# A selective scan with tiles of 32 channels by 4 states, its convolution read from PSUM, and the gate product on POOL

**Profiler page.** One profiled execution on the slowest core, in us unless ns is written; L12 is line 12 of the kernel. 1 busy time (PEld: TensorE's weight loads), 2 busy tenths in 40 slices (PEclk: granted clock), 3 DMA queues, 4 the chain that ended last, 5 costly groups with the idle time before them and its releaser, 6 DMA issues. The chain is left out here.

```text
span 2640.6 us, 18367 instructions
## 1 busy us (share of the span) xinstructions
PE 2156.2 (82%) x5632; PEld 888.4 (34%) x5636; DVE 1769.5 (67%) x1854; ACT 803.6 (30%) x1214; POOL 897.1 (34%) x479
## 2 busy tenths in 40 slices
PE   6556678878868878887887876779899999889999
PEld 2111333332333332332333222234344444333443
DVE  2288697698689679679779769753338999833000
ACT  2344334334333433433433333321330000301211
POOL 0355345535535534644553554623000000600000
PEclk8767779979979878988987886889999999999999
DMA  3597878878888796897788888933100000566321
GB/s 114 152 237 196 233 189 224 227 202 221 234 207 212 216 237 183 225 238 199 215 232 196 211 228 202 260 95 108 40 0 0 0 0 0 215 248 241 119 80 56
DMA packets 150840, 441.74 MB, mean 167 GB/s; under 512 B 18193, under 2 KB 29897, under 8 KB 146146
## 3 DMA queue, kind: packets, MB, share of 16 engines
q1 hardware_dynamic: 146434, 416.58, 58.7%
q10 hardware_dynamic: 2304, 16.78, 1.5%
q0 software_dynamic: 2016, 7.34, 0.7%
HBM read 399.48 MB, written 41.16 MB: 167 GB/s over the span
## 5 line engine op out<-in xcount | busy, mean ns | idle before, releaser
L366 POOL TENSOR_TENSOR hs<-du_rep,b_rep 128x1024 f32<-128x1024 f32 x256 | 609.9, 2385 | 691.5 <-DMA du_rep<-du_d 410.8
L816 DVE TENSOR_TENSOR_SCAN hs<-ps,hs 128x512 f32<-128x512 f32 x512 | 605.0, 1209 | 214.7 <-ACT ps L406 205.2
L406 ACT ACTIVATE ps<-d_rep,a_rep 128x512 f32<-128x512 f32 x512 | 347.4, 687 | 486.3 <-DVE hs L816 285.9
L575 PE MATMUL ps<-mx,wud 128*128 128x512 f32 x512 | 282.2, 679 | 104.6 <-DMA wud<-in_wud_dram 53.2
L575 PE MATMUL ps<-hs,sel 128*32 128x512 f32 x1024 | 176.0, 767 | 167.8 <-DVE hs L824 167.8
L824 DVE TENSOR_TENSOR hs<-hs,ps 128x1024 f32<-128x1024 f32 x256 | 308.3, 1204 | 0.0
L575 PE MATMUL ps<-m_act,wud 128*128 128x512 f32 x512 | 248.5, 611 | 0.5 <-POOL m_act L374 0.5
L374 POOL TENSOR_TENSOR m_act<-m_act,ring 128x512 f32<-128x512 f32 x128 | 166.2, 1298 | 211.0 <-DMA ring<-comb_d 110.6
L488 ACT ACTIVATE m_act<-ps 128x512 f32<-128x512 f32 x160 | 95.3, 596 | 356.2 <-PE ps L575 356.1
L852 DVE SCALAR_TENSOR_TENSOR m_act<-m_act,ps 128x512 f32<-128x512 f32 x160 | 107.1, 670 | 142.0 <-ACT m_act L488 141.8
L575 PEld LDWEIGHTS ps<-mx,wud 128*128 128x128 f32 x512 | 100.3, 208 | 255.4 <-issue 178.4
(11 more groups left out here) (191 smaller groups left out, 2856.5 us busy)
## 6 DMA issues: line engine op xcount, KB each, us to landing
du_rep<-du_d SPq DMA_DIRECT2D x256, 512.0 KB, 8.9
d_rep<-delta_d SPq DMA_DIRECT2D x256, 512.0 KB, 7.4
wud<-in_wud_dram SPq DMA_DIRECT2D x128, 256.0 KB, 6.6
ring<-comb_d SPq DMA_DIRECT2D x128, 256.0 KB, 5.5
tw<-in_tw_dram SPq DMA_DIRECT2D x16, 1024.0 KB, 12.3
own_w<-mixed ACTq DMA_DIRECT2D x16, 1024.0 KB, 8.7
tw<-own_w SPq DMA_DIRECT2D x16, 1024.0 KB, 7.8
x_in<-in_x_dram SPq DMA_DIRECT2D x16, 512.0 KB, 11.2
```

Source lines behind the costliest of these rows:

```text
L366: G.tensor_tensor(hs[:, g % HS, :].rearrange("p (e t) -> p e t", e=2), du_rep[:, g % REP, :].rearrange("p (e t) -> p e t", e=2), spread_ov ...
L406: A.activation(ps[:, e, :], d_rep[:, g % REP, e * S:(e + 1) * S], ACT.Exp, scale=a_rep[:, t:t + 1])\
L575: return nc.tensor.matmul(o, w, x, start=first, stop=last)
L816: V.tensor_tensor_scan(h, ps[:, e, :], h, 0.0, ALU.mult, ALU.add).then_inc(scan_vector.sem, 1)
```

**Starting point.**

| what | value |
|---|---|
| median of 3 runs | 2645.59 us |
| the profiled execution: its own time / its span | 2642.39 us / 2640.6 us |
| TensorE matmul busy (share) | 2156.2 us (82%) |
| VectorE busy | 1769.5 us (67%) |
| ScalarE busy | 803.6 us (30%) |
| POOL busy | 897.1 us (34%) |
| moved by DMA, mean rate over the span | 441.74 MB, 167 GB/s |
| loads of replicated delta*u (to du_rep), 512.0 KB each | 256 |
| loads of replicated delta (to d_rep), 512.0 KB each | 256 |
| mean granted TensorE clock, share of full speed | 0.883 |
| the product with the skip weight (L829, VectorE), 32 times: start of the first and of the last | 160.1 us and 1749.3 us |

**Reference program.**

```python
xz = jnp.einsum('bld,de->ble', x, W_in)          # 256 -> 2 x 512
x_in, z = jnp.split(xz, 2, axis=-1)
conv = conv_bias + depthwise_conv(x_in, conv_w)  # 4 taps over time, 512 channels
u = jax.nn.silu(conv)
x_dbl = jnp.einsum('bld,de->ble', u, W_xproj)    # 512 -> 16 (dt) + 16 (B) + 16 (C)
delta = jax.nn.softplus(dt_lr @ W_dt + b_dt)     # 512 channels
A = -jnp.exp(A_log)                              # 512 channels x 16 states
h = exp(delta * A) * h + (delta * u) * Bm        # for each time, channel and state
y = sum_over_states(h * Cm) + D_skip * u
out = (y * jax.nn.silu(z)) @ W_out
```

**Patch.** A tile now holds 32 channels by 4 states instead of 8 channels by 16 states. One load of delta (or of delta*u) with 32 channels then serves four pairs, one for each group of 4 states. B and C are not projected to 128 replicated rows by TensorE: they come out of the same product as the low-rank step size (64 columns), are stored to DRAM, and are loaded replicated, one load of 512 KB for every two steps, with B and C beside each other. ScalarE copies C to its PSUM bank every second step instead of once a round. The convolution reads its input from PSUM bank 5, chunk by chunk, instead of a padded copy in SBUF. The product with the gate z is made by POOL at the head of a step instead of by VectorE. The diff, cut to its core:

```diff
-    w_x = sb("w_x", [P, DC, 2 * P + NS])
+    w_x = sb("w_x", [P, DC, 64])
...
-    sel = sb("sel", [P, 4, 32])
+    sel = sb("sel", [P, 32])
...
+    bc_t = dt_region[32:64, 1, :]
...
-    xpad = sb("xpad", [P, DC, S + TAPS - 1])
+    du = sb("du", [P, DC, S])
...
-    b_rep = sb("b_rep", [P, 2, S])
-    c_rep = sb("c_rep", [P, S])
+    bc_rep = sb("bc_rep", [P, REP, 2 * S])
...
-            def replicated(src, b, k):
-                c, i, jj = k // 8, k % 8 // 2, k % 2
-                rows = src[b % 2, c, 8 * i:8 * i + 8, 2 * jj:2 * jj + 2, :].rearrange("(o q) j t -> o q (j t)", o=1)
-                return rows.to_broadcast([NS, 8, 2 * S])
-
-            def load_pair(g):
-                b, k = pair_of(g)
-                if not 0 <= g < B * PAIRS:
-                    return
-                if k % 8 == 0:
-                    sp.wait_ge(delta_stored[k // 8], 32 * (b + 1))
+            def spread(src, b, c, jj):
+                rows = src[b % 2, c, :, 2 * jj:2 * jj + 2, :].rearrange("q (o j) t -> q o (j t)", o=1)
+                return rows.to_broadcast([32, 4, 2 * S])
+
+            def free_half(h):
+                b, at = divmod(h - REP, 2 * DC)
+                return b, at // 2 * 8 + 6 + at % 2
+
+            def load_du(b, c, jj):
+                h = (b * DC + c) * 2 + jj
+                sp.wait_ge(delta_stored[c], 32 * (b + 1))
+                if h >= REP:
+                    fb, fk = free_half(h)
+                    sp.wait_ge(input_pool.sem, input_pool.at(fb, f"k{fk}"))
+                sp.dma_start(du_rep[:, h % REP, :], spread(du_d, b, c, jj)).then_inc(du_loaded[h % REP], 16)
+
+            def load_delta(b, c, jj):
+                h = (b * DC + c) * 2 + jj
+                sp.wait_ge(delta_stored[c], 32 * (b + 1))
+                if h >= REP:
+                    fb, fk = free_half(h)
+                    sp.wait_ge(decay_scalar.sem, decay_scalar.at(fb, f"t{2 * fk + 1}"))
+                sp.dma_start(d_rep[:, h % REP, :], spread(delta_d, b, c, jj)).then_inc(d_loaded[h % REP], 16)
+
+            def load_bc(g):
+                b, at = divmod(g, PAIRS // 2)
+                if at == 0:
+                    sp.wait_ge(bc_stored, 16 * (b + 1))
                 if g >= REP:
-                    sp.wait_ge(input_pool.sem, input_pool.at(*name_k(g - REP)))
-                sp.dma_start(du_rep[:, g % REP, :], replicated(du_d, b, k)).then_inc(du_loaded[g % REP], 16)
-                if g >= REP:
-                    sp.wait_ge(decay_scalar.sem, decay_scalar.at(*last_tile(g - REP)))
-                sp.dma_start(d_rep[:, g % REP, :], replicated(delta_d, b, k)).then_inc(d_loaded[g % REP], 16)
+                    fb, fat = divmod(g - REP, PAIRS // 2)
+                    sp.wait_ge(input_pool.sem, input_pool.at(fb, f"k{2 * fat + 1}"))
+                    sp.wait_ge(c_scalar.sem, c_scalar.at(fb, f"c{fat}"))
+                rows = bc_d[b % 2, 4 * (at % 4):4 * (at % 4) + 4, :].rearrange("(o n) t -> o n t", o=1)
+                sp.dma_start(bc_rep[:, g % REP, :], rows.to_broadcast([32, 4, 2 * S])).then_inc(bc_loaded[g % REP], 16)
+
+            def load_scan(at):
+
+                b, k = divmod(at + 4, PAIRS)
+                if batch(b) is not None:
+                    if k % 8 == 0:
+                        load_du(b, k // 8, 0)
+                        load_delta(b, k // 8, 0)
+                    if k % 8 == 1:
+                        load_du(b, k // 8, 1)
+                    if k % 8 == 2:
+                        load_delta(b, k // 8, 1)
+                    if k % 2 == 0:
+                        load_bc(b * (PAIRS // 2) + k // 2)
 
...
+                load_scan(r * PAIRS + k)
+                if n is not None and k == 22:
+                    sp.wait_ge(dt_scalar.sem, dt_scalar.at(n, "bc"))
+                    sp.dma_start(bc_d[n % 2].rearrange("n (x t) -> (n x) t", x=2), bc_t).then_inc(bc_stored, 16)
...
-                    pool.wait_ge(bc_scalar.sem, bc_scalar.at(b, "b"))
+                h, bc = (b * DC + k // 8) * 2 + k % 2, g // 2
+                pool.wait_ge(bc_loaded[bc % REP], 16 * (bc // REP + 1))
                 if g >= HS:
                     pb, pk = pair_of(g - HS)
                     pool.wait_ge(y_tensor.sem, y_tensor.at(pb, f"y{pk // 2}"))
-                pool.wait_ge(du_loaded[g % REP], 16 * (g // REP + 1))
+                pool.wait_ge(du_loaded[h % REP], 16 * (h // REP + 1))
                 G.tensor_tensor(hs[:, g % HS, :].rearrange("p (e t) -> p e t", e=2),
-                                du_rep[:, g % REP, :].rearrange("p (e t) -> p e t", e=2),
-                                spread_over(b_rep[:, b % 2, :], 2), ALU.mult).then_inc(input_pool.sem, 1)
+                                du_rep[:, h % REP, :].rearrange("p (e t) -> p e t", e=2),
+                                spread_over(bc_rep[:, bc % REP, 0:S], 2), ALU.mult).then_inc(input_pool.sem, 1)
 
...
+            def gated(b, c):
+                pool.wait_ge(skip_vector.sem, skip_vector.at(b, f"skip{c}"))
+                pool.wait_ge(zg_vector.sem, zg_vector.at(b, f"zg{c}"))
+                v = u[:, b % 2, c, :]
+                G.tensor_tensor(v, v, zg[:, c, :], ALU.mult).then_inc(gate_pool.sem, 1)
+
             for r in range(-1, B + 1):
-                m, n = batch(r - 1), batch(r + 1)
+                b, m, n = batch(r), batch(r - 1), batch(r + 1)
                 for k in range(PAIRS):
+                    if m is not None and k == 1:
+                        gated(m, 3)
+                    if b is not None and k in (10, 18, 26):
+                        gated(b, k // 8 - 1)
                     inject(r * PAIRS + k + 2)
...
-            def set_c(b):
-                if b:
-                    act.wait_ge(read_vector.sem, read_vector.at(b - 1, f"k{PAIRS - 1}"))
-                act.wait_ge(bc_scalar.sem, bc_scalar.at(b, "c"))
-                A.activation(ps[:, 2, :], c_rep[:], ACT.Copy).then_inc(c_scalar.sem, 1)
+            def set_c(b, at):
+                g = b * (PAIRS // 2) + at
+                if g:
+                    pb, pk = pair_of(2 * g - 1)
+                    act.wait_ge(read_vector.sem, read_vector.at(pb, f"k{pk}"))
+                act.wait_ge(bc_loaded[g % REP], 16 * (g // REP + 1))
+                A.activation(ps[:, 2, :], bc_rep[:, g % REP, S:], ACT.Copy).then_inc(c_scalar.sem, 1)
...
-                A.activation(xpad[:, c, TAPS - 1:], ps[:, 5, :], ACT.Copy).then_inc(x_scalar.sem, 1)
-                act.wait_ge(x_scalar.sem, x_scalar.at(n, f"x{c}"))
-                A.activation(u_raw[:, c, :], xpad[:, c, TAPS - 1:], ACT.Identity,
+                A.activation(u_raw[:, c, :], ps[:, 5, :], ACT.Identity,
                              scale=taps[:, c, TAPS - 1:TAPS], bias=tap_b[:, c:c + 1]).then_inc(x_scalar.sem, 1)
 
...
+                if n:
+                    act.wait_ge(bc_stored, 16 * n)
+                A.activation(bc_t, ps[32:64, 5, :], ACT.Copy).then_inc(dt_scalar.sem, 1)
 
...
-                    if k == 0:
-                        set_c(b)
+                    if k % 2 == 0:
...
-                        take_x(n, (10, 11, 13, 14).index(k))
-                    if k == 16:
+                    if 13 <= k <= 16:
+                        take_x(n, k - 13)
...
             def x_part(m, n, c):
-                if c == 0:
+                if c:
+                    pe.wait_ge(conv_vector.sem, conv_vector.at(n, f"x{c - 1}{TAPS - 1}"))
+                else:
                     pe.wait_ge(front_vector.sem, front_vector.at(n, "xn"))
                     if m is not None:
-                        pe.wait_ge(route_scalar.sem, route_scalar.at(m, "e"))
-                elif c == 2 and m is not None:
-                    pe.wait_ge(route_scalar.sem, route_scalar.at(m, "comb_t"))
-                else:
-                    pe.wait_ge(x_scalar.sem, x_scalar.at(n, f"x{c - 1}"))
+                        pe.wait_ge(route_scalar.sem, route_scalar.at(m, "comb_t"))
                 inner(n, c).then_inc(x_tensor.sem, 1)
...
-            def states(n, name, at):
-                if name == "c":
-                    pe.wait_ge(dt_scalar.sem, dt_scalar.at(n, "pos3"))
-                else:
-                    pe.wait_ge(bc_scalar.sem, bc_scalar.at(n, "c"))
-                for c in range(DC):
-                    last = mm(ps[:, 5, :], w_x[:, c, at:at + P], u[:, n % 2, c, :], c == 0, c == DC - 1)
-                last.then_inc(bc_tensor.sem, 1)
...
-                    last = mm(ps[32 * j:32 * j + 32, 3, :], sel[:, i, :], hs[:, g % HS, (j % 2) * S:(j % 2 + 1) * S],
+                    last = mm(ps[32 * j:32 * j + 32, 3, :], sel[:], hs[:, g % HS, (j % 2) * S:(j % 2 + 1) * S],
...
-                    dve.wait_ge(c_scalar.sem, c_scalar.at(b, "c"))
+                if k % 2 == 0:
+                    dve.wait_ge(c_scalar.sem, c_scalar.at(b, f"c{k // 2}"))
                 dve.wait_ge(scan_vector.sem, scan_vector.at(b, f"t{2 * k + 1}"))
                 h = halves(hs[:, g % HS, :])
...
```

(103 more changed lines are left out.)

34 lines of the change are left out of this document (9 added, 25 removed).

**After the run.** Run time went down by 3.0%.

The kernel after took 2562.83 us in the median of 4 runs (2561.92 to 2571.86), beside 2645.99 us for the kernel before (2637.17 to 2648.92, 4 runs). The ratio is 0.9699 with a 95% interval of 0.9667 to 0.973: about 80 us faster, where 185 us were forecast and 2380 to 2550 us was the range. The profiled execution is one that took 2571.86 us, 9 us above the median.

The account below looks back on a forecast made before the run. VectorE, TensorE and DMA were all taken as near their limit, with VectorE's idle time deciding. Seven rounds at 25 us (175) plus about 10 for the first gave 2645 - 185 = 2460 us, 8 times in 10 within 2380 to 2550.

Parts of the forecast that it names:

- The DMA queue no longer paces anything: Replicated loads, each round: 8 + 8 + 16 loads instead of 64, 16.8 MB less of about 45 MB, or 76 us of traffic.
- Of the 25 us a round that scans wait for decays, 17 are gone: VectorE's scans waiting for ScalarE's decays: 17 of 25 us a round counted as gone.
- Waits for TensorE take some back, 8 of 11.8 us stay: VectorE in each round: of 11.8 us of work removed, 8 us counted as gain, since waits for TensorE take some back.
- VectorE's saved work, 11.8 us a round: VectorE: four gate products gone (5.4 us) and twelve convolution steps from 1235 to about 700 ns (6.4 us) a round.
- the danger in full rounds: TensorE: the PSUM bank, held by the convolution, makes it wait in order in front of the experts' matmuls.
- My price for the case that it came true in full: Held PSUM bank and POOL's gate product lose 10 us a round, TensorE's clock lower: 2665 us; slower had chance 0.03.
- a mean round of 205 us: Round length in the kernel before, taken from the table as (1749.3 - 160.1) / 7.75.
- My 25 us a round: Seven rounds beside experts: 17 us of decay waits and 8 us of VectorE work gone in each.
- my 10 us for the first round: First round, without experts: a gain of about 10 us.
- 175 us forecast for seven rounds: Seven rounds beside experts: 25 us gained in each, 175 us in all.

**Why the prediction was right in its direction and wrong in its size.**

**The main cause.** The kernel became faster because the replicated loads of delta and of delta*u, 64 a round before, became 16 that are kept for four pairs. The kernel before with this pattern of loads alone took 2537.64 us beside 2645.03 us, a ratio of 0.9602 (0.957 to 0.9635). That is more than the whole change gave (0.9699, 0.9667 to 0.973). The other parts together, with the new loads of B and C, took about 25 us back: in the profiled executions 17 us ahead of the first scan and 3 us in each full round.

**"The DMA queue no longer paces anything": right in outcome, too simple in cause.** I costed the bytes, 76 us of traffic a round. Half the bytes in the same loads gave only 28 us (0.9893; some 39 without the 11 us that zeroing the unused half cost at the start), because a load could not be issued before its buffer was free: of the 1220 us from 280 to 1500, SyncE stood 714.2 in front of the load of delta until ScalarE had used the old one. A fourth buffer alone gave only 17 us (0.9936), with the loads landing 10.3 and 13.7 us after their issue instead of 7.2 and 9.2. Both together gave 71 us (0.9734). In the full rounds they gained 4.7, 3.8 and together 9.6 us a round. So bytes and buffers each had a part; that one hides the other is not shown.

**"Of the 25 us a round that scans wait for decays, 17 are gone": this step failed.** From 280 to 1500 us of each trace VectorE waited 135.6 us before and 118.0 us after for decays, which is 23.8 and 19.8 us a round at 214.3 and 204.6 us a round. Four were gone, not seventeen. Even with the new pattern of loads alone 76.0 us stayed, 12.6 a round. Most of the wait was never the DMA's: ScalarE makes the decays in order with its other work and stands in front of TensorE's products for the next batch. Setting beside each wait of VectorE for a decay the longest wait of ScalarE that ended within it gives a rough split, over the six full rounds. Before, 62 of 146 us stood behind a late load (10.3 a round), 71 behind TensorE and 13 behind neither. After, it was 12, 74 and 28 of 114 us; with the pattern of loads alone 0, 60 and 16 of 76. So at most 10 us a round could go, and 8 went, while the waits behind neither, in which ScalarE was at work on something else, rose from 13 to 28 us. Fifteen more copies of C a round are its new work; that they are the cause is not shown. The timeline of ScalarE in the kernel after (start us, duration, in brackets its idle time and what ended it):

```profile
1038.74 0.69 ACT L444 ACTIVATE ps<-d_rep,a_rep 128x512 f32<-128x512 f32 x1
1043.54 0.59 ACT L501 ACTIVATE dt_region<-ps 16x512 f32<-16x512 f32 x1 [4.12 <-PE ps L608]
1044.15 0.59 ACT L504 ACTIVATE dt_region<-ps 32x512 f32<-32x512 f32 x1
1044.65 0.67 ACT L444 ACTIVATE ps<-d_rep,a_rep 128x512 f32<-128x512 f32 x1
```

and VectorE at the same place:

```profile
1041.12 1.21 DVE L833 TENSOR_TENSOR_SCAN hs<-ps,hs 128x512 f32<-128x512 f32 x1
1045.42 1.22 DVE L833 TENSOR_TENSOR_SCAN hs<-ps,hs 128x512 f32<-128x512 f32 x1 [3.09 <-ACT ps L444]
```

The page names ScalarE as what VectorE waited for. ScalarE itself had waited 4.12 us for the low-rank product in front of a 0.67 us decay whose delta had long been there. I took two thirds of such waits for the DMA's, since the wait of ScalarE for delta (47.3 us in 400) nearly matched VectorE's (49.4 us). The two numbers match by chance: they are different waits in part.

**"Waits for TensorE take some back, 8 of 11.8 us stay": too little was set aside.** The residual, which needs the output projection of TensorE, waited 15.5 us over its 8 executions before and 53.9 us after. It waited 55 us too with the loads' pattern alone, still 45.8 us with the gate product back on VectorE, and 50.4 us with the output projection moved ahead of the token products. So neither step alone removes it. TensorE in the kernel after, and VectorE's residual behind it:

```profile
897.53 8.83 PE L608 MATMUL ps<-x_in,tok_w 128*128 128x512 f32 x16
906.20 7.03 PE L608 MATMUL ps<-u,w_out 128*128 128x512 f32 x16
...
913.27 1.23 DVE L855 SCALAR_TENSOR_TENSOR hT<-ps,hT 128x1024 f32<-128x1024 f32 x1 [6.27 <-PE ps L608]
```

and the same place in the kernel before:

```profile
920.74 8.71 PE L575 MATMUL ps<-x_in,tok_w 128*128 128x512 f32 x16
929.29 7.03 PE L575 MATMUL ps<-u,w_out 128*128 128x512 f32 x16
...
934.70 1.23 DVE L816 TENSOR_TENSOR_SCAN hs<-ps,hs 128x512 f32<-128x512 f32 x1 [5.81 <-ACT ps L406]
```

TensorE works through the same products in both, 15.6 and 15.7 us without a gap. Before, VectorE stood 5.81 us for a decay meanwhile, and the projection was ready when it came to the residual. After, that decay is in time, and VectorE stands 6.27 us at the residual instead. The late decays had covered TensorE's work at the turn of a round.

**VectorE's saved work, 11.8 us a round: the parts were sized well, but something came back.** Convolution steps fell from 1235 to 749 ns, about 6 us a round, and the four gate products left, 5.4 us. Over the six full rounds VectorE was busy 171.0 us a round before and 163.1 after, 7.9 less. But the product that makes u rose from 1298 to 2416 ns, two a round, and the routing's pair sums from 180 to 602 ns in the mean, six a round: 2.2 + 2.5 us back, though their own work is the same. In every full round one pair sum of the six took 2331 to 2374 ns, about as long as one injection of POOL, the instruction that makes (delta*u)*B (2355 ns). The one at 949.9 us ended at 952.2, as did the injection that POOL had begun at 949.8. The Trainium skill, "SBUF — State Buffer", section "SBUF: two separate sides", says that VectorE's instructions with two SBUF inputs and GpSimd's instructions that read SBUF take one pair of ports as an exclusive lock, for the whole instruction. The trace agrees: the same convolution step ran 736 to 2842 ns while both its tensors were in SBUF, and 739 to 751 ns in 96 executions once one came from PSUM. Which instructions meet is a matter of where the steps fall: with the gate product back on VectorE the pair sums took 180 ns, and with half the bytes and four buffers, POOL's work as before, 537 ns. The gate product's removal is itself not resolved: with it back on VectorE the ratio was 0.9722 (0.9678 to 0.9766).

**The start was left out.** The convolution now holds the one PSUM bank for a whole chunk, until its taps are through; I named that only as the danger in full rounds. It costs where nothing else runs: the first scan starts at 120.4 us instead of 102.2. With the convolution part alone it starts late as well, at 115.2 us, since POOL's first work on delta waited 95.1 us instead of 82.0, and that kernel took 1.0076 (1.0049 to 1.0103) of the time before, about 20 us more. Of the 18.2 us some 13 are this chain. The other 5 differ from execution to execution: the change with only the output projection moved, the same code up to there, began to scan at 115.2 us. The granted clock of TensorE up to the first scan was 0.87 before, 0.71 in the change's execution and 0.80 in that other one. In the full rounds the danger came true in small: the wait for the first tap, which is new, took 1.8 us a round. My price for the case that it came true in full (10 us lost a round and 2665 us) doesn't add up: 10 us a round over seven or eight rounds take 70 to 80 us off a gain of 185, and the rest was put on a lower clock without a size.

**The rounds are not alike.** I took a mean round of 205 us; the full ones took 214.3. My 25 us a round came true in round 7, which prepares no batch (26.7 us less), and my 10 us for the first round too (12.8 us). For round 7 this is in part luck, as it runs no convolution, whose saving was in the 25 us: the pattern of loads alone gave 26.8 us there. In the six rounds that prepare a batch, run experts and scan, it was 9.7 us each: 7.9 us less work on VectorE and 1.8 us less idle time. There the chains of the preparation and TensorE's work end the waits that the loads had ended before. Of 175 us forecast for seven rounds, 85 came: 58.2 + 26.7. With the 12.8 us of the first round, and 18.2 us lost ahead of it, that leaves 79.5 us. The profiled execution lost a further 9.0 us behind the last round, where the code is the same; it is also 9 us above the median of its kernel. I do not count this to the change, but it stays open: with the gate product back on VectorE that stretch took 888.0 us as well, in an execution at its kernel's median.

**What to carry to other kernels.**

A wait that the profile puts down to a producer is that producer's in-order queue: before counting it as gone, look at what the producer itself stood in front of, in each step, and count only the steps where that was the thing removed. A late load can have two causes, the rate of the queue and the release of its buffer; look at what the issuing engine stood in front of, and test both together before calling either harmless. Price the rounds of a pipeline one kind at a time (the start, a round with everything in it, one without preparation), since the same change was worth -18, 10 and 27 us in them. And when an experiment adds work of its own, such as zeroing a buffer, read its gain by stage: here 11 us of it were hidden at the start.

**What the runs showed of the hardware that was not expected.**

An instruction of 180 ns can take 2374 ns when it reads two SBUF tensors while POOL works, so a change that moves steps against each other can lengthen rows of VectorE that it doesn't touch. Loads of 512 KB took 7.2 and 9.2 us from issue to landing at a DMA share of 0.83, and 10.3 and 13.7 us at a share of 0.89, when they were issued a step earlier (600 to 1000 us).

TensorE's clock stands at its lower level (1.2 GHz) for a part of every round. Its mean over the six full rounds was 0.86 before, 0.85 after and 0.88 with the pattern of loads alone. Windows of the kernel after from 920 to 960 us (span, then busy us and instructions of PE, PEld, VectorE, ScalarE and POOL, the granted clock, the DMA share, GB/s):

```profile
920.00:928.00 8.00, 7.07 (x29) 2.83 (x28) 8.00 (x8) 5.06 (x7) 3.75 (x2) 1.00 0.27 100
928.00:936.00 8.00, 5.09 (x27) 3.35 (x27) 7.48 (x8) 5.07 (x7) 2.82 (x2) 0.54 0.47 160
...
952.00:960.00 8.00, 2.53 (x3) 1.18 (x4) 7.69 (x19) 2.37 (x4) 0.15 (x1) 0.50 0.00 0
```

VectorE is full in these rows with the norm and routing steps. TensorE is busy 7.07 us of 8 at the full clock, then 5.09 and later 2.53 us, and the granted clock is 0.50. The products with the shared expert's weights, many of which fall into such a stretch, took 945 ns each in the mean before and 981 ns after, against 592 ns for products of the same size elsewhere in the round. What the clock cost the rounds is not shown. Three kernels came to the same full round of 204.6 to 204.7 us: the one after, the one with the gate product back on VectorE, and the one with half the bytes and four buffers, which has the old convolution and 64 loads a round. The pattern of loads alone came to 201.6. This was seen, not explained.
